# Sorted experts: the second weight matrix loaded in the expert block, and sums over batches by shifted additions

**Trace summary.** The page is one execution under the profiler, slowest core; times in us unless marked ns, Lnnn a source line. Parts: engine busy times, 40 slices in busy tenths (PEclk is TensorE's granted clock), DMA queues, the critical chain, the costliest instruction groups (busy, mean ns, idle before and its releaser), DMA issues. The chain is left out here.

```text
span 2217.9 us, 34815 instructions
## 1 busy us (share of the span) xinstructions
PE 1811.9 (82%) x12218; PEld 1317.7 (59%) x12218; DVE 1254.3 (57%) x2525; ACT 796.2 (36%) x1875; POOL 266.8 (12%) x299
## 2 busy tenths in 40 slices
PE   0499999996688592999599999997996697399977
PEld 0255655554565461666488888886664475266654
DVE  3356666666465425667576666666785222456562
ACT  1154444442243130555233343332563121144430
POOL 0000000000000102100032232221210101142210
PEclk9999999998698595999799999998798699599995
DMA  4200000000500112000111111111442310100000
GB/s 147 83 8 8 8 7 7 7 0 5 176 1 0 43 46 58 22 15 9 40 39 55 39 38 52 43 38 26 120 119 81 119 31 30 60 15 15 16 10 17
DMA packets 71456, 91.58 MB, mean 41 GB/s; under 512 B 9579, under 2 KB 61931, under 8 KB 71279
## 3 DMA queue, kind: packets, MB, share of 16 engines
q1 hardware_dynamic: 69710, 82.73, 12.1%
q0 software_dynamic: 1536, 3.67, 0.6%
q10 hardware_dynamic: 96, 3.67, 0.4%
HBM read 83.63 MB, written 10.09 MB: 42 GB/s over the span
## 5 line engine op out<-in xcount | busy, mean ns | idle before, releaser
L1337 DVE TENSOR_REDUCE a_nmax<-ps 112x2 f32<-112x750 f32 x192 | 171.4, 934 | 109.3 <-PE ps L1168 68.4
L1188 PEld LDWEIGHTS ps<-ident,a_probs 112*125 112x125 f32 x1152 | 157.3, 193 | 86.8 <-DVE a_probsT L1329 43.6
L1188 PE MATMUL ps<-ident,a_probs 112*125 112x112 f32 x1152 | 195.1, 292 | 12.7 <-DVE a_probsT L1329 12.7
L1259 ACT ACTIVATE a_probs<-ps,a_nmax 112x375 f32<-112x375 f32 x384 | 188.4, 574 | 10.1 <-DVE a_nmax L1337 9.4
L1676 PE MATMUL ps<-e_x_high,e_w_high 128*114 128x448 f32 (+1 forms) x432 | 160.7, 372 | 24.0 <-DVE e_down_low L1801 14.5
L1677 PE MATMUL ps<-e_x_low,e_w_high 128*114 128x448 f32 (+1 forms) x432 | 159.1, 368 | 0.0
L1678 PE MATMUL ps<-e_x_high,e_w_low 128*114 128x448 f32 (+1 forms) x432 | 159.0, 368 | 0.0
L1329 DVE COPY a_probsT<-ps 125x336 f32<-125x336 f32 x288 | 136.5, 501 | 30.4 <-PE ps L1188 28.1
L222 PE MATMUL ps<-ident,xn 112*128 112x112 f32 x144 | 29.2, 398 | 148.8 <-DVE xn L182 136.8
L1735 ACT ACTIVATE e_sig<-ps 114x448 f32<-114x448 f32 (+1 forms) x108 | 58.6, 542 | 216.2 <-PE ps L1678 216.2
L1775 DVE TENSOR_TENSOR e_gated<-ps,e_sig 114x448 f32<-114x448 f32 (+1 forms) x108 | 67.0, 621 | 106.4 <-ACT e_sig L1735 106.4
(11 more groups left out here) (356 smaller groups left out, 3866.8 us busy)
## 6 DMA issues: line engine op xcount, KB each, us to landing
e_w<-in_L_ffn_W SPq DMA_DIRECT2D x16, 1024.0 KB, 9.8
e_w_loaded<-in_L_ffn_W SPq DMA_DIRECT2D x36, 341.0 KB
e_w<-in_L_ffn_w SPq DMA_DIRECT2D x16, 512.0 KB, 8.4
a_cT<-in_ctxT SPq DMA_DIRECT2D x16, 375.0 KB, 3.0
e_down_loaded<-in_L_ffn_W SPq DMA_DIRECT2D x18, 228.0 KB
sorted_x<-in_zeros ACTq DMA_DIRECT2D x2, 1792.0 KB, 12.1
e_x_tile<-sorted_x SPq DMA_DIRECT2D x14, 256.0 KB, 2.8
sorted_y<-e_o_tile SPq DMA_DIRECT2D x28, 128.0 KB, 1.7
```

The costliest lines, as they stand in the source:

```text
L1188: last = nc.tensor.transpose(ps[0:KT, TURN[at % 2], t * TQ:(t + 1) * TQ], probs[:, at % 8, t * KT:(t + 1) * KT], ident[0:TQ, 0:TQ])
L1259: nc.scalar.activation(probs[:, (4 * i + j) % 8, :], ps[0:TQ, j, 0:CK], ACT.Exp, bias=nmax[:, i % 8, j:j + 1]).then_inc(exped, 1)
L1337: nc.vector.tensor_reduce(nmax[:, i % 8, 2 * pair:2 * pair + 2], ps[0:TQ, 2 * pair:2 * pair + 2, 0:CK], AX.X, ALU.max, negate=True).then_i ...
```

**Starting point.**

| what | before |
|---|---|
| time, median of 3 runs (lowest to highest) | 2216.23 us (2215.17 to 2222.22) |
| profiled execution: time, span | 2219.74 us, 2217.9 us |
| TensorE products (PE), weight loads (PEld) busy | 1811.9 us (82%), 1317.7 us (59%) |
| VectorE (DVE), ScalarE (ACT), GpSimd (POOL) busy | 1254.3 us (57%), 796.2 us (36%), 266.8 us (12%) |
| mean granted TensorE clock | 0.9 of full speed |
| DMA | 91.58 MB, mean 41 GB/s |

**Reference program.**

```python
x = x + jnp.tanh(g_ffn[2]) * _L2_ffn_ref(_layernorm(x, axis=-1), ...)

def _L2_ffn_ref(x, router_W, router_b, W1, b1, W2, b2):
    logits = jnp.einsum('bsd,de->bse', x.astype(jnp.float32), router_W) + router_b
    probs = jax.nn.softmax(logits, axis=-1)
    top1 = jnp.argmax(probs, axis=-1)
    mask = jax.nn.one_hot(top1, N_EXPERTS, dtype=x.dtype)
    gates = mask * probs.astype(x.dtype)
    h = jax.nn.relu(jnp.einsum('bsd,edf->besf', x, W1) + b1[:, None, :])
    y = jnp.einsum('besf,efd->besd', h, W2) + b2[:, None, :]
    out = jnp.einsum('bse,besd->bsd', gates, y)
    return out
```

**Change tried.** The loads of the second matrix of layer 2 are no longer issued by SyncE at the end of the norm's block, but first thing in the expert block, ahead of the wait for the scatters. In both expert blocks, the sums of `sel` over batches are no longer accumulated by TensorE with one product per batch. VectorE adds to `sel` itself shifted by one batch, then by two, then by four, with four batches of zeros ahead of it, which gives the running sums over batches; TensorE then needs three products: the triangle with `sel`, the square of ones with the running sums shifted by one batch (added to the first), and the square of ones with the last running sum. GpSimd writes the zeros at the start of the block.

```diff
-def sparse_experts(nc, core, tag, kind, A, rows, xT, gates, y, F, w1, w2, weights_landed, xs, ys, before_it):
+def sparse_experts(nc, core, tag, kind, A, rows, xT, gates, y, F, w1, w2, weights_landed, xs, ys, before_it, late=()):
...
-        shifted, exps, sel = sb("shifted", [TQ, B, E]), sb("exps", [TQ, B, E]), sb("sel", [TQ, B, E])
+        shifted, exps = sb("shifted", [TQ, B, E]), sb("exps", [TQ, B, E])
+        sums = [sb(f"sums{j}", [TQ, 4 + B, E]) for j in range(4)]
+        sel = sums[0][:, 4:, :]
...
         @block.sync
         def _(sp):
+            for to, src in late:
+                sp.dma_start(to, src).then_inc(weight_sem, 16)
             sp.wait_ge(scattered, 16 * B * (turn_no + 1))
...
         @block.gpsimd
         def _(pool):
+            for t in sums:
+                nc.gpsimd.memset(t[:, 0:4, :], 0.0).then_inc(pads_ready, 1)
             pool.wait_ge(slots_ready, 1)
...
             pe.wait_ge(sel_ready, 1)
-            nc.tensor.matmul(ps[0:TQ, 1, 0:B * E], strict, sel[:].rearrange("p b e -> p (b e)"), start=True, stop=False)
-            for b in range(B - 1):
-                last = nc.tensor.matmul(ps[0:TQ, 1, (b + 1) * E:B * E].rearrange("p (b e) -> p b e", e=E), ones,
-                                        bcast(sel[:, b, :], 1, B - 1 - b), start=False, stop=b == B - 2)
-            for b in range(B):
-                last = nc.tensor.matmul(ps[0:TQ, 2, 0:E], ones, sel[:, b, :], start=b == 0, stop=b == B - 1)
-            last.then_inc(ranked, 1)
+            nc.tensor.matmul(ps[0:TQ, 1, 0:B * E], strict, sel.rearrange("p b e -> p (b e)"), start=True, stop=False)
+            pe.wait_ge(sel_ready, 2)
+            nc.tensor.matmul(ps[0:TQ, 1, 0:B * E], ones, sums[3][:, 3:3 + B, :].rearrange("p b e -> p (b e)"), start=False, stop=True)
+            nc.tensor.matmul(ps[0:TQ, 2, 0:E], ones, sums[3][:, 3 + B, :], start=True, stop=True).then_inc(ranked, 1)
...
-                v.scalar_tensor_tensor(sel[:], one_hot, 0.5, is_top, ALU.is_lt, ALU.mult).then_inc(sel_ready, 1)
+                dve.wait_ge(pads_ready, 4)
+                v.scalar_tensor_tensor(sel, one_hot, 0.5, is_top, ALU.is_lt, ALU.mult).then_inc(sel_ready, 1)
+            dve.wait_ge(sel_ready, 1)
+            for j in range(3):
+                step = v.tensor_tensor(sums[j + 1][:, 4:, :], sums[j][:, 4:, :], sums[j][:, 4 - 2 ** j:4 + B - 2 ** j, :], ALU.add)
+                if j < 2:
+                    chain.step(step)
+            step.then_inc(sel_ready, 1)
...
-            normal = lambda: layernorm_all(nc, core, "l5a", x, xn, xT=xnT, settle=True, prefetch=(landed, down))
-            sparse_experts(nc, core, "e2", "top1", moe, xn, xnT, gates, y, 1024, w1, w2, (landed, 16 * 16), sorted_x[1], sorted_y[1], normal)
+            normal = lambda: layernorm_all(nc, core, "l5a", x, xn, xT=xnT, settle=True)
+            sparse_experts(nc, core, "e2", "top1", moe, xn, xnT, gates, y, 1024, w1, w2, (landed, 16 * 16), sorted_x[1], sorted_y[1], normal, late=down)
```

More of the change, by code:

```diff
@@ L1843, in sparse_experts @@
         logits_ready, steps, exp_asked, exp_ready = sem("logits_ready"), sem("steps"), sem("exp_asked"), sem("exp_ready")
-        sel_ready, ranked, slots_ready, tiles_ready = sem("sel_ready"), sem("ranked"), sem("slots_ready"), sem("tiles_ready")
+        pads_ready, sel_ready, ranked, slots_ready, tiles_ready = sem("pads_ready"), sem("sel_ready"), sem("ranked"), sem("slots_ready"), sem("tiles_ready")
         gates_ready, gatesT_ready, gatesT_copied = sem("gates_ready"), sem("gatesT_ready"), sem("gatesT_copied")
@@ L2044, in _ @@
                 chain.step(v.scalar_tensor_tensor(one_hot, one_hot, 0.5, is_top, ALU.is_lt, ALU.mult))
-                v.tensor_tensor(sel[:].rearrange("p b (g e) -> p b g e", e=2), epick[:], bcast(one_hot, 3, 2), ALU.mult).then_inc(sel_ready, 1)
-            else:
-                v.scalar_tensor_tensor(sel[:], one_hot, 0.5, is_top, ALU.is_lt, ALU.mult).then_inc(sel_ready, 1)
+                dve.wait_ge(pads_ready, 4)
+                v.tensor_tensor(sel.rearrange("p b (g e) -> p b g e", e=2), epick[:], bcast(one_hot, 3, 2), ALU.mult).then_inc(sel_ready, 1)
+            else:
+                dve.wait_ge(pads_ready, 4)
+                v.scalar_tensor_tensor(sel, one_hot, 0.5, is_top, ALU.is_lt, ALU.mult).then_inc(sel_ready, 1)
[5 more added lines that the diff above has]
+            step.then_inc(sel_ready, 1)
             dve.wait_ge(ranked, 1)
@@ L2056, in _ @@
             chain.step(v.scalar_tensor_tensor(ties[:], bcast(first[:], 1, B), float(P), rank, ALU.mult, ALU.add))
-            chain.step(v.tensor_tensor(ties[:], ties[:], sel[:], ALU.mult))
+            chain.step(v.tensor_tensor(ties[:], ties[:], sel, ALU.mult))
             chain.step(v.tensor_reduce(slot[:], ties[:], AX.X, ALU.add))
@@ L2073, in _ @@
                 chain.step(v.tensor_tensor(einv[:], einv[:], bcast(inv[:], 2, G), ALU.mult))
-                chain.step(v.tensor_tensor(gates[:, :, 0:E].rearrange("p b (g e) -> p b g e", e=2), sel[:].rearrange("p b (g e) -> p b g e", e=2),
+                chain.step(v.tensor_tensor(gates[:, :, 0:E].rearrange("p b (g e) -> p b g e", e=2), sel.rearrange("p b (g e) -> p b g e", e=2),
                                            bcast(einv[:], 3, 2), ALU.mult))
             else:
-                chain.step(v.tensor_tensor(gates[:, :, 0:E], sel[:], bcast(inv[:], 2, E), ALU.mult))
+                chain.step(v.tensor_tensor(gates[:, :, 0:E], sel, bcast(inv[:], 2, E), ALU.mult))
             v.tensor_reduce(prob[:], gates[:, :, 0:E], AX.X, ALU.add).then_inc(gates_ready, 1)
```

**Effect.** Faster: a run takes 0.77% less time than it did.

The changed kernel takes 2201.07 us (median of 6 runs, 2199.26 to 2205.67) against 2218.89 us for the kernel before in runs beside it: a ratio of 0.9923, 95% interval 0.9906 to 0.9940, which is 17 us less (13 to 21; the two medians differ by 17.8). The profiled execution's span fell from 2217.9 to 2198.6 us.

The account below looks back on a forecast made before the run. It took the engines to wait for one another in turn, TensorE mostly idle, ahead of the expert blocks' tile loops. 12.8 + 8.4 - 2.2 = 19 us less gave 2197 us, range 2192 to 2205.

Parts of the forecast that it names:

- the norm's block was held open by SyncE issuing loads: Second expert block: with the eight loads moved, the norm's block closes about 0.3 us after the last copy; 12.8 us less.
- The ranking: Both expert blocks: VectorE's 6.23 us wait for sixteen products becomes 2.0 us; 4.2 us less each, 8.4 in all.
- the hand-over between the engines: In each ranking, about 0.45 us of the 2.0 us expected, beside the three adds and four passes.
- What was given back: Second expert block: first scatter runs against the later loads and the first tile's load queues behind them; 2.2 us lost.
- 265 GB/s over 1726 to 1733: Second expert block: loads read as moving up to about 1733, so issued 4 us later they would land near 1737.
- The strongest way to the other side: Changed waits keep TensorE at half clock through some seven more tiles, about 3 us each, ending at 2218 us.

**Why the prediction was right.**

The forecast was 2197 us (2192 to 2205) and faster; 2201.07 us lies inside the range, with 17 us gained where 19 were summed up.

**Main cause: the norm's block was held open by SyncE issuing loads.** In the kernel before, the norm's work ended at 1710.75 us, while SyncE issued eight 1 MB loads for 16.42 us up to 1723.46, and the router could not start before 1723.90. The first two issues took 1.0 us together, most of the later ones 2.6 us each. With the loads moved alone, the router started 0.31 us behind the norm's last copy instead of 13.15, and the kernel gained 14 us (9 to 19). The forecast put this term at 12.8 us; the two profiles show 12.84. About 1.1 us of it was chance: one small load ahead of the eight took 1.54 us to issue instead of 0.41 in the profile that the forecast read. With the loads left in the norm's block and only the sums changed, the wait was 12.05 us, so 11.7 us is the size of the term without that delay.

That it is the issue which holds the block, and not the transfer, shows with two of the eight loads left in the norm's block: the router started 0.31 us after the last copy, before either of the two loads had landed. The kernel before shows it too: its router started at 1723.90, while the loads went on moving at 386 GB/s until about 1731.

**The ranking.** Sixteen products are replaced by three adds on VectorE and three products. Forecast 4.2 us less in each expert block, 8.4 in all; 2.0 us were expected from the start of the adds to the use of the ranks, and 1.75 were measured. The stretch from the router to the first scatter of the second block fell from 17.20 to 12.75 us, 4.45 less, and in the first block it fell by 4.47. The kernel with the sums changed alone gained 7 us (4 to 9.5), in accord with twice 4.45. The forecast was low by about 0.25 us a block because it priced the hand-over between the engines too high: it took 0.75 us for the adds, 0.8 for the four passes behind them and 0.45 for the hand-over, where the trace shows 0.74, 0.92 and about 0.1. That the first product runs beneath the adds was already in its sum.

**What was given back.** Forecast 2.2 us in the second block, measured 2.58: from the last scatter's issue to the first tile's load it is 5.14 us instead of 2.56. The size was about right, but one half of the reason was wrong. The forecast had the scatters run against the late loads, and also the first tile's load queue behind those loads on SyncE's queue. The second did not happen: the tile's load was issued at 1733.12, when the eight loads had moved, and from its issue to the first transposes it took 2.98 us, against 2.99 before. All of the loss lies in the landing of the scatters, while the transfer engines were full at 389 GB/s. That SyncE was still issuing is not the reason either: it was done at 1723.44, before the last four scatters were issued. With half of the loads issued behind the first tiles, or two of them 4 us sooner, the scatters had landed 2.56 and 2.57 us after the last issue; with the sums changed alone, memsets included, 2.57. So the loads in flight are the cause.

That the loads landed about when the forecast said was luck. It read a window's mean, 265 GB/s over 1726 to 1733, as loads moving up to 1733; they were done at about 1731, so moved 4 us later they would have been done near 1735, not 1737. In the changed kernel they took about 2 us longer beside the scatters, which the forecast had not priced, and ended 26.3 us after the norm's last copy; the misread window had given the forecast the same.

The Trainium skill (DMA: Bandwidth & Descriptors, section Issuing engines are not separate DMA queues) says that transfers started by different engines run on the same 16 transfer engines and interleave. The trace agrees: GpSimd's scatters and SyncE's loads together moved 389 GB/s, hardly more than the loads alone (385 GB/s in the 7 us before the scatters). The same section of the Trainium skill calls the issuing engine's time usually small beside the transfer; here it was not, 16.42 us of issue for loads that moved for some 24 us.

**The edits do not add up.** From the norm's first small load to the first transposes of the second block it took 54.01 us before, 41.23 with the loads moved alone, 48.46 with the sums alone and 39.26 with both: 12.78 and 5.55 us less by themselves, but 14.75 together. About 1.1 of the missing 3.6 us is the chance delay in the profile of the kernel before, which both single gains contain. The rest is the loss above. The ranking's gain brings the scatters forward into the time when the late loads are in flight, which costs 2.58 us; with the loads moved alone, the last scatter is issued 26.1 us after the loads begin instead of 21.6, and nothing is lost.

The strongest way to the other side, TensorE staying at half clock through seven more tiles, did not come: from the first transposes to the end of the kernel it was 462.43 us before and 462.50 after, and the granted clock over the second block's tiles was 0.93 in both. In the first block the clock did rise later than before: it was 0.62 over the first 13 us of the tiles instead of 0.80, and the fourth tile's transposes came 12.49 us behind the first's instead of 10.51. But with the loads moved alone, which leaves that block as it was, they came after 12.56 us at a clock of 0.60, so these 2 us are not shown to come from the edit.

The second block's net gain by these sizes is 11.7 + 4.45 - 2.58 = 13.6 us, the first block's 4.47, in all 18.0 us. The measured 17 us (13 to 21) agrees. Against the 19 us forecast, the hold of the norm's block was taken 1.1 too large, the ranking 0.5 too small and the loss 0.4 too small.

**What to carry to other kernels.**

A queue of large loads at the end of a block costs the issuing engine's time, not only bandwidth: look for a block that closes at the end of a row of issues with nothing else running, and put there only as many loads as are issued within the block's own work. When a load is moved later, look for the transfer that decides the next step and ask whether the two are now in flight together; the last of those transfers alone counts. Two edits that each gain can meet in such a place, so size them together.

**What the runs showed of the hardware.**

Of eight 1 MB loads issued in a row by SyncE the first took 0.38 us to issue and the median one 2.63 us, at 385 GB/s the time in which 1 MB is moved (2.7 us): behind the first few, issue goes at the pace of the transfer. With these loads in flight the scatters took up to 5.3 us from issue to landing, median 5.2 over the eight scatters of that block, where the kernel before showed 2.5 to 2.8.
